# A selective-scan kernel: input products divided anew between VectorE and GpSimd, the bf16 split moved to TensorE and ScalarE, all steps in a new order

**Trace summary.** How to read it: one execution, slowest core, us unless ns; L and a number is a source line. 1 busy time by engine, 2 the same in 40 slices (tenths; PEclk the granted TensorE clock), 3 DMA queues, 4 the chain that set the end, 5 groups by cost and what they waited for, 6 DMA issues and landing times. The chain is left out here.

```text
span 19481.5 us, 265854 instructions
## 1 busy us (share of the span) xinstructions
PE 16213.7 (83%) x71884; PEld 6078.0 (31%) x71884; DVE 17515.2 (90%) x12669; ACT 12420.1 (64%) x13763; POOL 14115.8 (72%) x6340
## 2 busy tenths in 40 slices
PE   8999998888888888888888888888888888888887
PEld 5665555222222222222222222222222222222222
DVE  5565665999999999999999999999999999999999
ACT  5556665666666666666666666666666666666666
POOL 0000000888888888888888888888888888888888
PEclk9888888999999999999999999999999999999998
DMA  3322231666666666666666666666666666666665
GB/s 90 72 59 59 70 89 51 204 209 210 208 210 208 211 208 210 209 210 207 210 209 210 208 209 209 210 210 209 210 208 210 209 211 208 210 210 210 208 211 194
DMA packets 1146992, 3592.65 MB, mean 184 GB/s; under 512 B 152160, under 2 KB 252624, under 8 KB 1137488
## 3 DMA queue, kind: packets, MB, share of 16 engines
q1 hardware_dynamic: 1146704, 3589.23, 57.4%
HBM read 3399.90 MB, written 188.74 MB: 184 GB/s over the span
## 5 line engine op out<-in xcount | busy, mean ns | idle before, releaser
L1346 POOL TENSOR_TENSOR m_hc<-m_h,m_hc 128x1024 f32<-128x1024 f32 x4608 | 10787.1, 2360 | 1939.6 <-DVE m_h L1315 1938.7
L1315 DVE TENSOR_TENSOR_SCAN m_h<-m_decay,m_h,m_slots 128x1024 f32<-128x1024 f32 x3456 | 8069.9, 2342 | 442.4 <-DVE m_slots L1299 401.7
L1355 POOL TENSOR_TENSOR m_bsb<-m_du,m_bsb 128x1024 f32<-128x1024 f32 x1152 | 2711.8, 2354 | 3409.1 <-DVE m_du L1337 3409.1
L1076 PE MATMUL m_y_ps<-m_hc,m_ident 64*64 64x512 f32 x36864 | 4740.6, 613 | 0.3 <-POOL m_hc L1346 0.3
L1068 PE MATMUL m_slots<-m_parts,m_sel 96*128 96x512 bf16 x6912 | 2258.9, 411 | 2504.8 <-DVE m_h L1315 2504.8
L1299 DVE TENSOR_TENSOR m_slots<-m_du,m_slots 128x1024 f32<-128x1024 f32 x3456 | 4155.9, 1210 | 137.0 <-PE m_slots L1068 125.5
L1257 ACT ACTIVATE m_decay<-m_delta,m_a_neg 128x1024 f32<-128x1024 f32 x3456 | 3760.7, 1139 | 129.1 <-DVE m_h L1315 122.1
L1252 ACT ACTIVATE m_slots<-m_delta,m_a_neg 128x1024 f32<-128x1024 f32 x1152 | 1282.3, 1113 | 3095.3 <-DVE m_h L1315 3095.3
L1315 DVE TENSOR_TENSOR_SCAN m_h<-m_slots,m_h,m_bsb 128x1024 f32<-128x1024 f32 x1152 | 2678.1, 2325 | 0.9 <-ACT m_slots L1252 0.9
L1068 PEld LDWEIGHTS m_slots<-m_parts,m_sel 96*128 96x128 bf16 x6912 | 423.0, 99 | 5251.1 <-DVE m_h L1315 4639.4
L1076 PEld LDWEIGHTS m_y_ps<-m_hc,m_ident 64*64 64x64 f32 x36864 | 1164.2, 136 | 2775.9 <-issue 2775.9
(11 more groups left out here) (223 smaller groups left out, 18232.7 us busy)
## 6 DMA issues: line engine op xcount, KB each, us to landing
m_hc<-c_scratch SPq DMA_DIRECT2D x4608, 512.0 KB, 4.9
m_bsb<-b_scratch SPq DMA_DIRECT2D x1152, 512.0 KB, 4.2
m_u<-u_scratch SPq DMA_DIRECT2D x288, 256.8 KB, 5.1
m_u<-u_scratch SPq DMA_DIRECT2D x288, 256.5 KB, 4.7
f_big<-in_x_dram SPq DMA_DIRECT2D x144, 512.0 KB, 6.8
u_scratch<-f_acc SPq DMA_DIRECT2D x288, 256.0 KB, 3.2
m_ures<-u_scratch SPq DMA_DIRECT2D x576, 128.0 KB, 4.1
out_dram<-m_ost SPq DMA_DIRECT2D x576, 128.0 KB, 2.3
```

Source lines behind the costliest of these rows:

```text
L1076: mm = pe.matmul(y_ps[j * C:(j + 1) * C, r, :], ident[r * C:(r + 1) * C, r * C:(r + 1) * C], hc[r * C:(r + 1) * C, n % RING, j * TOK:(j + ...
L1315: dve.tensor_tensor_scan(h[:, n, :], a, b, h[:, n, MAC - 1:MAC], ALU.mult, ALU.add).then_inc(scan_done, 1)
L1346: pool.tensor_tensor(hc[:, n % RING, :], h[:, n, :], hc[:, n % RING, :], ALU.mult).then_inc(hc_done, 1)
L1355: pool.tensor_tensor(b, du[q][:, :, :].rearrange("p j t -> p (j t)"), b, ALU.mult).then_inc(dbuy_done, 1)
```

**Timings so far.**

| | before |
|---|---|
| time, median of 3 runs (lowest to highest) | 19448.49 us (19441.54 to 19451.96) |
| the profiled execution's own time | 19484.77 us |
| its span | 19481.5 us |
| VectorE (DVE) busy, whole span | 17515.2 us (90%) |
| TensorE (PE) busy | 16213.7 us (83%) |
| GpSimd (POOL) busy | 14115.8 us (72%) |
| ScalarE (ACT) busy | 12420.1 us (64%) |
| DMA, mean | 184 GB/s |

**Task.**

```python
xz = u @ in_proj_w.T
xh, z = (xz[:, :d_inner], xz[:, d_inner:])
...
xc = jax.nn.silu(conv)
dbc = xc @ x_proj_w.T
dt = dbc[:, :dt_rank]
Bm = dbc[:, dt_rank:dt_rank + D_STATE]
Cm = dbc[:, dt_rank + D_STATE:]
delta = jax.nn.softplus(dt @ dt_proj_w.T + dt_proj_b)
A = -jnp.exp(A_log)

def step(h, t):
    d, b, c, xt = t
    h = h * jnp.exp(d[:, None] * A) + (d * xt)[:, None] * b[None, :]
    return (h, h @ c)
_, ys = jax.lax.scan(step, h0, (delta, Bm, Cm, xc))
y = ys + xc * D
y = y * jax.nn.silu(z)
...
p = y @ proj_w.T + proj_b
p = (p - mu) * jax.lax.rsqrt(var + LN_EPS) * ln_g + ln_b
out = jnp.transpose(jax.nn.silu(p).reshape(B, H, W, C), (0, 3, 1, 2))
return out + x
```

**Modification.** One more state is moved to the POOLED kind (2, 5, 8, 11, 14 in place of 2, 6, 10, 14), so GpSimd makes five of the 16 input products and VectorE eleven; there is one more broadcast load of B a pass. The subtractions that split B are made by TensorE: ScalarE copies the 128 rows of B and C to SBUF in place of 64, TensorE multiplies them with the identity and adds the bf16 parts with minus one (`resta`, `restb`), and ScalarE writes the last part (`lo`). The decays of the FUSED kind are put in slot n % 4 in place of their index % 4. The order of all five engines' steps is another. New constants `minus0` and `minus1` are made once.

```diff
--- before.py
+++ after.py
@@ -17,7 +17,7 @@
 A_RING = 4
 RING = 8
 B_RING = 2
-POOLED = (2, 6, 10, 14)
+POOLED = (2, 5, 8, 11, 14)
 FUSED = tuple(n for n in range(NS) if n not in POOLED)
 EXP_LN = "natural_log_exp_and_others"
 LN = "natural_log"
@@ -39,28 +39,30 @@
 
 
 PE_ORDER = order("""
-    sum11- sum12- b1 sum13- sum14- conv0+ conv1+ sum15- b3 b4 z+ skip sum0 sum1 b5 sum2 bc+ b7 pout- sum3
-    b8 var- sum4 sum5 b9 dt0+ dt1+ sum6 sum7 b11 sum8 b12 sum9 b13 soft0+ soft1+ b15 sum10 b0+
+    dt1+ sum5 sum6 sum7 b12 sum8 b13 soft0+ soft1+ b15 sum9 sum10 b0+ conv0++ b1+ sum11 sum12 sum13 sum14
+    conv1++ b3+ sum15 z++ b4+ skip+ bc++ sum0+ pout b6+ resta++ b7+ sum1+ sum2+ restb++ var sum3+ sum4+ b9+
+    dt0++ b10+
 """)
 ACT_ORDER = order("""
-    exp14- delta exp15- exp0 exp1 exp2 siluout-- silux+ exp3 exp4 siluz+ exp5 exp7 exp8 exp9 exp6 rows+ hi+
-    square- center- mid+ exp11 exp12 varln- exp10 abs+ sexp+ varexp- plus+ relu+ exp13 sln+ lost+
+    exp13 exp15 exp14 delta+ exp0+ exp1+ exp3+ exp2+ siluout- silux++ siluz++ exp4+ rows++ exp5+ hi++ exp6+
+    square center exp7+ exp9+ mid++ exp8+ lo++ varln exp10+ exp12+ abs++ relu++ sexp++ exp11+ plus++ varexp
+    lost++ sln++
 """)
 DVE_ORDER = order("""
-    scan13-- scan14-- input15-- du- scan15-- input0- scan0- input1- scan1- scan2- gate-- input3- input4-
-    scan3- scan4- input5- scan5- scan6- input7- rest scan7- input8- scan8- lo input9- scan9- scan10- input11-
-    scan11- input12- scan12- input13-
+    gate-- input3- input4- scan3- scan4- scan5- input6- input7- scan6- scan7- scan8- input9- input10- scan9-
+    scan10- scan11- input12- input13- scan12- scan13- scan14- input15- du scan15- input0 input1 scan0 scan1
+    scan2
 """)
 POOL_ORDER = order("""
-    hc11- hc12- hc13- hc14- hc15- input2 hc0 hc1 hc2 input6 hc3 hc4 hc5 hc6 hc7 input10 hc8 hc9 hc10 norm-
-    input14 residual--
+    input2+ hc15 input5+ hc0+ hc1+ hc2+ hc3+ hc4+ input8+ hc5+ hc6+ hc7+ input11+ hc8+ hc9+ hc10+ input14+
+    hc11+ norm residual- hc12+ hc13+ hc14+
 """)
 SP_ORDER = order("""
-    load++ bload6 cload2 cload3 cload4 cload5 cload6 cload7 bload10 cload8 cload9 cload10 cstore+ bload14
-    cload11 res-- cload12 cload13 cload14 cload15 cload0+ bload2+ store-- cload1+
+    load++ bload5 cload1 cload2 cload3 cload4 cload5 bload8 cload6 cload7 cload8 cstore+ bload11 cload9
+    cload10 cload11 bload14 cload12 cload13 res-- cload14 cload15 cload0+ bload2+ store--
 """)
 BANKS = {("conv", 0): 0, ("conv", 1): 1, ("z", 0): 2, ("dt", 0): 0, ("dt", 1): 1, ("soft", 0): 0, ("soft", 1): 1,
-         ("bc", 0): 1, ("pout", 0): 0, ("var", 0): 0}
+         ("bc", 0): 1, ("resta", 0): 1, ("restb", 0): 1, ("pout", 0): 0, ("var", 0): 0}
 
...
-        bank_freed = {"conv": xc_done, "z": sz_done, "dt": relu_done, "soft": du_done, "bc": lo_done, "pout": center_done, "var": var_done}
+        bank_freed = {"conv": xc_done, "z": sz_done, "dt": relu_done, "soft": du_done, "bc": hi_done, "resta": mid_done, "restb": lo_done, "pout": center_done, "var": var_done}
...
+            def rest0(f, q, _):
+
+                wait_bank(pe, f, "resta")
+                pe.wait_ge(hi_done, f + 1)
+                at = BANKS["resta", 0]
+                pe.matmul(proj[0:64, at, :], ident[:, 0:64], rows[:, :], start=True, stop=False)
+                pe.matmul(proj[0:64, at, :], minus0[:, :], parts[q][:, :], start=False, stop=True).then_inc(rest0_ready, 1)
+
+            def rest1(f, q, _):
+
+                wait_bank(pe, f, "restb")
+                pe.wait_ge(mid_done, f + 1)
+                at = BANKS["restb", 0]
+                pe.matmul(proj[0:32, at, :], ident[:, 0:32], rows[:, :], start=True, stop=False)
+                pe.matmul(proj[0:32, at, :], minus1[:, :], parts[q][:, :], start=False, stop=True).then_inc(rest1_ready, 1)
+
...
             def bc_rows(f, q, _):
 
                 act.wait_ge(bc_ready, f + 1)
+                wait(act, rest1_ready, f)
                 wait(act, bc_stored, f * 64)
-                act.activation(rows[64:128, :], proj[64:128, BANKS["bc", 0], :], ACT.Copy).then_inc(rows_done, 1)
+                act.activation(rows[:, :], proj[:, BANKS["bc", 0], :], ACT.Copy).then_inc(rows_done, 1)
 
             def hi(f, q, _):
 
-                act.wait_ge(bc_ready, f + 1)
+                act.wait_ge(rows_done, f + 1)
                 act.activation(parts[q][:, :], proj[0:96, BANKS["bc", 0], :], ACT.Copy).then_inc(hi_done, 1)
 
             def mid(f, q, _):
-                act.wait_ge(rest_done, f + 1)
-                act.activation(parts[q][0:64, :], proj[0:64, BANKS["bc", 0], :], ACT.Copy).then_inc(mid_done, 1)
+                act.wait_ge(rest0_ready, f + 1)
+                act.activation(parts[q][0:64, :], proj[0:64, BANKS["resta", 0], :], ACT.Copy).then_inc(mid_done, 1)
+
+            def lo(f, q, _):
+                act.wait_ge(rest1_ready, f + 1)
+                act.activation(parts[q][0:32, :], proj[0:32, BANKS["restb", 0], :], ACT.Copy).then_inc(lo_done, 1)
 
...
-                    i = FUSED.index(n)
-                    wait(act, scan_done, scans_until(f, FUSED, i - A_RING))
-                    act.activation(decay[:, i % A_RING, :], delta[q][:, :, :].rearrange("p j t -> p (j t)"), ACT.Exp,
+                    before = next(m for m in range(n - A_RING, n - 4 * A_RING, -A_RING) if m % NS in FUSED)
+                    wait(act, scan_done, f * NS + (before + 1))
+                    act.activation(decay[:, n % A_RING, :], delta[q][:, :, :].rearrange("p j t -> p (j t)"), ACT.Exp,
                                    scale=a_neg[:, n:n + 1]).then_inc(exp_done, 1)
...
-                    a, b = decay[:, i % A_RING, :], slots[:, n % 2, :]
+                    a, b = decay[:, n % A_RING, :], slots[:, n % 2, :]
...
-            def rest(f, q, _):
-                dve.wait_ge(hi_done, f + 1)
-                dve.wait_ge(rows_done, f + 1)
-                b = BANKS["bc", 0]
-                dve.tensor_tensor(proj[0:96, b, :], proj[0:96, b, :], parts[q][:, :], ALU.subtract).then_inc(rest_done, 1)
-
-            def lo(f, q, _):
-                dve.wait_ge(mid_done, f + 1)
-                dve.tensor_tensor(parts[q][0:32, :], proj[0:32, BANKS["bc", 0], :], parts[q][0:32, :],
-                                  ALU.subtract).then_inc(lo_done, 1)
-
...
```

More of the change, by code:

```diff
@@ L848, in layer1 @@
         du = [sb(f"du{q}", [DI, 2, TOK]) for q in range(2)]
+        minus0 = sb("minus0", [96, 2 * 32], BF16)
+        minus1 = sb("minus1", [96, 32], BF16)
         parts = [sb(f"parts{q}", [96, TOK], BF16) for q in range(2)]
@@ L908, in layer1 @@
         hi_done = sem("hi_done")
-        rest_done = sem("rest_done")
+        rest0_ready = sem("rest0_ready")
+        rest1_ready = sem("rest1_ready")
         mid_done = sem("mid_done")
@@ L994, in _ @@
             load(sel_row[:, :], d["sel_row"])
-            sp.wait_ge(w_vec, 13)
+            sp.wait_ge(w_vec, 17)
             def load_u(f, q, _):
@@ L1057, in _ @@
             pe.matmul(slots[:, 0, 0:1], center[:, :], proj_b[:, :], start=True, stop=True).then_inc(w_pe, 1)
-            pe.wait_ge(w_vec, 13)
+            pe.wait_ge(w_vec, 17)
             pe.wait_ge(w_zero, 2)
@@ L1144, in _ @@
             run(pe, PE_ORDER, {"b": bcast, "sum": state_sum, "conv": conv, "z": z, "dt": dt, "bc": bc, "pout": pout, "var": var,
-                               "soft": soft, "skip": skip})
+                               "soft": soft, "skip": skip, "resta": rest0, "restb": rest1})
         @block.scalar
@@ L1155, in _ @@
             act.wait_ge(w_act, 3)
-            act.wait_ge(w_vec, 13)
+            act.wait_ge(w_vec, 17)
             def with_table(name, step):
@@ L1262, in _ @@
                                  "plus": soft_plus, "lost": soft_lost, "delta": step_size,
-                                 "rows": bc_rows, "hi": hi, "mid": mid, "square": square, "center": center_p,
+                                 "rows": bc_rows, "hi": hi, "mid": mid, "lo": lo, "square": square, "center": center_p,
                                  "varln": with_table(EXP_LN, var_ln), "varexp": with_table(EXP_LN, var_exp),
@@ L1290, in _ @@
             dve.memset(h[:, :, MAC - 1:MAC], 0.0).then_inc(w_vec, 1)
+            dve.memset(minus1[:, :], 0.0).then_inc(w_vec, 1)
+            dve.tensor_scalar(minus0[:, :], ident[0:96, 0:64], -1.0, None, ALU.mult).then_inc(w_vec, 1)
+            dve.wait_ge(w_vec, 14)
+            for k in (32, 64):
+                dve.tensor_scalar(minus1[k:k + 32, :], ident[k:k + 32, k:k + 32], -1.0, None, ALU.mult).then_inc(w_vec, 1)
             dve.tensor_scalar(w_skip[:, :], ident[:, :], skip_d[:, 0:1], None, ALU.mult).then_inc(w_vec, 1)
-            dve.wait_ge(w_vec, 13)
+            dve.wait_ge(w_vec, 17)
             def input_of(f, q, n):
@@ L1337, in step_input @@
                 dve.tensor_tensor(du[q][:, :, :], proj[:, :, :], xc[q][:, :, :], ALU.mult).then_inc(du_done, 1)
```

(2 more changed lines are left out.)

**After the run.** Change in run time: -6.6%.

| | before | after |
|---|---|---|
| time, median | 19448.83 us (19441.54 to 19451.96, 4 runs) | 18165.81 us (18163.54 to 18177.75, 4 runs) |
| ratio, 95% interval | | 0.9342 (0.9326 to 0.9358) |
| span of the profiled execution | 19481.5 us | 18161.9 us |
| VectorE busy | 17515.2 us (90%) | 16660.0 us (92%) |
| GpSimd busy | 14115.8 us (72%) | 14751.8 us (81%) |

What follows compares the result with a forecast made beforehand. VectorE was taken to bound layer 1's pass, before and after (about 52.0 us, GpSimd 51.4); with 0.3 us for mutual waits, 52.3 us. 288 x 3.45 = 994 us off gave 18,455 us, between 18,330 and 18,720.

Steps and rivals of the forecast that it cites:

- VectorE limits the kernel before, and three steps leave it: Layer 1's pass of 55.75 us: VectorE loses an input product and two subtractions, worth 2.3 us a pass.
- The gain of the new order: VectorE in layer 1: no scan directly follows its own input product, giving back up to 1.4 us more a pass.
- VectorE's need of 52.0 us after: VectorE's pass in layer 1 would need about 52.0 us, a little less if waits for TensorE shrink.
- GpSimd comes up to 51.4 us: GpSimd in layer 1: 49.0 us of work a pass plus one more product of 2.33 us.
- 0.3 us for two full engines that wait for each other: Added to layer 1's pass because VectorE and GpSimd, both nearly full, wait for each other: 52.3 us.
- TensorE, ScalarE and DMA stay below: Layer 1: TensorE (45.5 us a pass, about 1.7 more), ScalarE (36.3 us) and DMA (share about 0.72) don't limit.
- The slower rival: GpSimd keeps 6.7 us of scan waits: 58.1 us a pass, about 20,130 us; slower by over 0.2% had chance 0.03.

**Why the time fell by more than was forecast.**

What happened, by the traces: a pass of 1,024 tokens fell from 55.75 us to 51.2 us, and 288 x 4.55 us = 1,310 us is the difference of the profiled spans (1,320 us) within 1%. Before, VectorE set the pass. About half of the gain, 2.3 us a pass or 665 us, is the work that left it; about as much, 2.2 us a pass or some 620 us, is that scans no longer directly follow the product that they read. GpSimd took the limit over with 51.2 us of work a pass and no idle time (busy 5999.59 us of 6,000). These shares are worked out from the traces; no run with one part alone stands behind them, and the two parts are not independent: one of the subtractions had stood between a product and its scan, so with the subtractions gone and the order kept there would have been one more scan right behind its product, 0.27 us dearer.

Point by point:

- **VectorE limits the kernel before, and three steps leave it: right.** Its pass before was one stretch of back-to-back steps. From 9995.75 to 10051.17 us, from the step that gates one pass to the same step of the next, it took 55.42 us; eight scans stood behind their own product (8 x 0.27 = 2.2 us) and one product came 0.16 us late, which leaves 53.1 us of work. Less the input product (1.14 us from start to start) and the two subtractions (0.60 and 0.58 us), that is 50.8 us, and the pass after shows 50.6 us without waits.
- **The gain of the new order was mis-sized: here the prediction failed.** In the new order no scan stands right behind its own input product, and that came true. The prediction valued it at the idle time that the profile books at these scans, 204.7 us in 143.5 passes or 1.43 us a pass. There are two errors in that. The idle time of 0.19 us is not the whole cost of a place: a product started 1.39 to 1.40 us ahead of its own scan and 1.13 us ahead of an instruction that does not read it, so a place costs 0.27 us. And there are more places: the profile books some under the engine that finished last by a hair (96 of them, 18.4 us, under ScalarE's decay), so it is 1,150 in 143.5 passes, 8.0 a pass. 8.0 x 0.27 is 2.2 us, not 1.43.
- **VectorE's need of 52.0 us after: too high by 0.9 us.** It was reached by taking 2.3 and 1.43 us from 55.75, so it kept the 0.7 to 0.8 us of the order that 1.43 leaves out of 2.2. Against it stand 51.1 us, the mean of thirty early passes (3,430 to 4,965 us), in which none of VectorE's waits leads straight to GpSimd. The prediction had the number to see this in hand: it could have added up the steps from start to start instead of subtracting from the pass.
- **GpSimd comes up to 51.4 us: right within 0.2 us, measured 51.2 us.** Its products start 2.32 us apart; the prediction took 2.33 us, and the 49.0 us that it started from are busy time, which counts the end of the last record before each gap. That VectorE would still be the slower one was wrong, as its sum was too high.
- **0.3 us for two full engines that wait for each other: not seen.** The mutual waits were taken up by work queued ahead: GpSimd runs late by enough that its next scan is always there (it waits for scans 3.2 us in all from 3,400 us on). VectorE needs three things of it: the input products of the five states, each state's product with C of the pass before (only then may the scan write there again), and, through TensorE's sums, all products with C before its gate. In the 8,000 us from 8,000 us on no idle time of VectorE's scans is booked, and the gate waits 6.8 us in all. The pass of 51.2 us is GpSimd's bare work.
- **TensorE, ScalarE and DMA stay below: right.** DMA's share is 0.73 (0.72 forecast). TensorE got more work and a higher granted clock, 0.97 for 0.92.
- **The slower rival, GpSimd keeping 6.7 us of waits a pass: did not come.** Those waits were slack of an engine that had less to do than VectorE, and they vanished as its work came up and VectorE's pass got shorter.

The forecast was a pass of 52.3 us and 51.2 us were measured. With 2.2 us for the order VectorE's sum would have been about 51.25 us, below the 51.4 us of GpSimd, and the forecast 51.4 + 0.3 = 51.7 us. So the order's term is 0.6 of the 1.1 us, the 0.3 us for mutual waits came to nothing, and 0.2 us is GpSimd's work put too high. Over 288 passes 1.1 us would be about 317 us; the forecast missed by 289 us, because the profiled execution before, from which 55.75 us comes, was 36 us longer than the median from which the forecast subtracted (19,484.77 and 19,448.49 us).

The Trainium skill bears on one silent assumption, that five products on GpSimd cost what four cost, beside a VectorE that is never idle. "SBUF — State Buffer", section "Who interferes with whom", says that a VectorE instruction with at most one SBUF input, outside its two-port modes, does not contend with GpSimd. The trace agrees: in each of VectorE's products and scans here one of the two streamed operands lies in PSUM, and GpSimd's products started 2.32 us apart before (four in 9.31 us, the last of them lasting 2.35) and 2.32 us apart after, with VectorE busy 99% of the time.

**What to carry to other kernels.**

When an engine is full, size its next version by adding up its steps from start to start, each in the neighbourhood that it will have, and not by subtracting the waits that a profile books: a step behind the one that it depends on costs its idle time and the lost overlap as well. With that sum for each nearly full engine, take the largest as the new pass; where the steps are ordered so that each has work queued ahead, the waits of an engine below its limit can be slack, as GpSimd's 6.7 us a pass were here. Once two engines are level, as here with 51.2 and 51.1 us, moving work from one to the other gains at most the difference between them, 0.1 us. These lessons rest on one trace of each of two kernels.

**What the runs showed of the hardware that was not expected.**

- Two neighbouring VectorE instructions of 1,024 elements that don't depend on each other overlap in the records by 0.07 to 0.09 us (a product lasts 1.21 us and the next starts after 1.13); a scan that reads what the product just ahead of it wrote, and waits for its semaphore, starts 0.19 us after its end.
- GpSimd's recorded durations grew from a mean of 2,360 ns to 2,475 ns (window 8,000 to 16,000 us) for the same product while the spacing of starts stayed at 2.32 us: the records overlap. It is not constant after the change: the median is 2,349 ns from 5,000 to 6,000 us and 2,557 ns from 12,000 to 13,000 us, with GpSimd never waiting for a scan in either, so why the records grow stays open. The Trainium skill, "Perfetto Trace Analysis", section "GPSIMD Engine Instruction", advises to time GpSimd by the spacing of starts and not by the reported duration; the trace agrees, as 16 x 2.475 and 5 x 2.502 us alone would already make 52.1 us in a pass of 51.2.
- TensorE's granted clock in the steady passes went from 0.92 to 0.97 with 8% more busy time in 6,000 us (5273.42 for 4893.16 us). Single stretches still ran at the lower level: from 10026.6 to 10029.4 us, behind a wait of TensorE for VectorE, the granted clock was 0.51 (1.2 GHz), and from 10029.5 to 10034.5 us 1.00 (2.4 GHz).
- A stretch at the lower clock reached VectorE directly. From 3777.8 to 3783.7 us after, behind two waits of TensorE for scans (2.54 and 0.59 us), the granted clock was 0.56 (mostly 1.2 GHz), and pairs of 128x512 matmuls took 1.92 us; from 3783.8 to 3787.1 us it was 1.00 (2.4 GHz), and such pairs took 1.02 us. The spread of B behind them came late, and VectorE waited 1.90 us for it. One pass earlier, at 3728.5 us, the pairs already took 1.02 us, and VectorE did not wait at that step.
